# Where a residual sum, a top-k step and the last output tiles stand in a fused two-layer kernel

### Which function is being tuned?

```python
# x: (2, 1024, 256)
xn = layernorm(x)
# layer 0: 32 query heads, 8 key/value heads of 64, window of 64 keys; feed-forward 256 -> 704 -> 256
x = x + attn0(xn, w_qkv, w_out, q_norm_w, k_norm_w) + ffn0(xn, ...)
xn = layernorm(x)
# layer 1: 16 heads of 16, all 1024 keys, and a routed feed-forward
...
ctx = softmax(rope(Q) @ rope(K).T / 4) @ V
attn1 = ctx @ W_out + xn
weights = (xn @ W_r).squeeze(-1) + b_r
topk_vals, topk_idx = top_k(weights, 64)        # of 1024 tokens of each batch entry
...
x = x + attn1 + ffn1
```

### What does the change do?

In layer 0, VectorE makes the low part at the head of the slot, ahead of the residual sum. In the ranking, the free slot of the 16 moves from the last place (`r == 15`) to the fourth (`r == 3`, a `g == 1` slot); the steps behind it come one slot later. The last pair of tiles keeps the old places. At the end of layer 1, the last item's context is normalised by VectorE straight from PSUM, without ScalarE's copy; the last turns and their copies go by pairs of tiles (VectorE and ScalarE in turn) in place of fours; the last two output tiles have a bank of their own each, and are summed and stored singly. The outputs of the two singles go to `y_z`.

```diff
--- before.py
+++ after.py
@@ -157,8 +157,9 @@
 
 def ranking(s):
 
-    i, m = divmod(s - 3 * G - 6, 2 * G)
-    return (i, m) if 0 <= i < NI and m < CAP // 4 - 1 else (None, None)
+    i, r = divmod(s - 3 * G - 6, 2 * G)
+    pause = 3 if i < NI - 1 else 2 * G - 1
+    return (i, r - (r > pause)) if 0 <= i < NI and r != pause else (None, None)
 
 
 def wait(eng, sem, count):
@@ -606,6 +607,13 @@
 
             for s in TIMES:
                 g = s % G
+                n, k, ok = at(s, LAG_O)
+                b = k % 2
+                if ok:
+                    dve.wait_ge(s_["act_at"], n * G + k + 1)
+                    wait(dve, s_["pe_W"], n * G + k - 1)
+                    dve.tensor_tensor(atl[:, b, :, :, :].rearrange("p a h q -> p h a q"), atv,
+                                      ath[:, b, :, :, :].rearrange("p a h q -> p h a q"), ALU.subtract).then_inc(s_["dve_al"], 1)
                 n = s // G - 2
                 if g == 1 and 0 <= n < NT:
 
@@ -614,13 +622,6 @@
                     dve.wait_ge(xc_ld[par], n // 2 * 16 + 16)
                     dve.scalar_tensor_tensor(xc[:, par, :], ob[:, 0:D], 1.0 / (WS * VS), xc[:, par, :], ALU.mult, ALU.add
                                              ).then_inc(s_["dve_x1"], 1)
-                n, k, ok = at(s, LAG_O)
-                b = k % 2
-                if ok:
-                    dve.wait_ge(s_["act_at"], n * G + k + 1)
-                    wait(dve, s_["pe_W"], n * G + k - 1)
-                    dve.tensor_tensor(atl[:, b, :, :, :].rearrange("p a h q -> p h a q"), atv,
-                                      ath[:, b, :, :, :].rearrange("p a h q -> p h a q"), ALU.subtract).then_inc(s_["dve_al"], 1)
                 n, k, ok = at(s, LAG_A)
                 b = k % 2
                 if ok:
@@ -1173,8 +1174,10 @@
         sc = ps("sc1", [P, NSC, S // 2])
         acc = ps("acc", [P, S // 2])
         y_b = [mx[:, j // 2, j % 2 * (S // 2):(j % 2 + 1) * (S // 2)] for j in range(NI // 2)]
+        y_z = [mx[:, 1, S // 2:S // 2 + D], acc[:, 0:D]]
         y_a = [mx[:, i % 3 // 2, i % 3 % 2 * (S // 2):i % 3 % 2 * (S // 2) + D] for i in range(NI)]
-        turned = [mx[:, 1, S // 2:S], mx[:, 1, S // 2:S], sc[:, 0, :], sc[:, 1, :]]
+        turned = [mx[:, 1, S // 2:S], mx[:, 1, S // 2:S]]
+        last = [sc[:, 0, 0:D], sc[:, 1, 0:D], sc[:, 2, 0:D], acc[:, 0:D]]
         sch = [sc[:, j, :].bitcast(F16) for j in range(NSC)]
 
         ld_w, ld_w1, ld_w2, ld_x1, st_ld = (sem(n) for n in "ld_w ld_w1 ld_w2 ld_x1 st_ld".split())
@@ -1239,12 +1242,16 @@
                     sp.dma_start(qt[row + r:row + r + 1, tile % 4, :],
                                  mrow[r * NI:(r + 1) * NI, t % 2, :]).then_inc(mr_st[t % 2], 16)
 
-            for j in range(NI // 2):
+            for j in range(NI // 2 - 1):
                 sp.wait_ge(s_["dve_y"], NI + j + 1)
                 sp.dma_start(out.rearrange("(i b p) d -> b p i d", b=B, p=P)[1, :, 2 * j:2 * j + 2, :],
                              ysb_b[:, 2 * j:2 * j + 2, :]).then_inc(y_st[j], 16)
+            for i in (NI - 2, NI - 1):
+                n = TILES[NI + i]
+                sp.wait_ge(s_["dve_y"], NI + i - 2)
+                sp.dma_start(out[n * P:(n + 1) * P, :], ysb_b[:, i, :]).then_inc(y_st[3], 16)
             for j in range(4):
-                sp.wait_ge(y_st[j], 16 * (NI // 4 + 1))
+                sp.wait_ge(y_st[j], 16 * (NI // 4 + 1 + j // 3))
 
 
         @block.scalar
@@ -1309,7 +1316,7 @@
                             act.wait_ge(s_["pe_sc"], SC["F", t - 2] + 1)
                         ev(acs[:, t % 2, :], acc[:, 0:D]).then_inc(s_["act_acc"], 1)
                     t = fold_at(c, u)
-                    if t is not None:
+                    if t is not None and t < ITEMS - 1:
                         k = SC["F", t]
                         act.wait_ge(s_["pe_sc"], k + 1)
                         wait(act, s_["pool_ctx"], t - 1)
@@ -1328,8 +1335,9 @@
                         act.wait_ge(ld_w, 16)
                         ev(wou_hi[:, :, :], wou_f, YS).then_inc(s_["wou_hi"], 1)
 
-            act.wait_ge(s_["pe_ct"], 4)
-            ev(ctt_b[:, 4:8, :], turned[3].rearrange("p (i t) -> p i t", i=4), YS * YS).then_inc(s_["act_ct"], 1)
+            for j in (1, 3):
+                act.wait_ge(s_["pe_ct"], 3 + j)
+                ev(ctt_b[:, 2 * j:2 * j + 2, :], last[j].rearrange("p (i t) -> p i t", i=2), YS * YS).then_inc(s_["act_ct"], 1)
 
 
         @block.vector
@@ -1439,21 +1447,29 @@
 
             t = ITEMS - 1
             b = t % 2
-            dve.wait_ge(s_["act_sc"], SC["F", t] + 1)
-            dve.reciprocal(rcs[:, b, :, :], ctf[:, b, :, :, D1]).then_inc(s_["dve_ctx"], 1)
+            folded = sc[:, SC["F", t] % NSC, 0:D].rearrange("p (j g e) -> p j g e", j=2, g=4)
+            dve.wait_ge(s_["pool_ctx"], t - 1)
+            dve.wait_ge(s_["pe_sc"], SC["F", t] + 1)
+            dve.reciprocal(rcs[:, b, :, :], folded[:, :, :, D1]).then_inc(s_["dve_ctx"], 1)
             dve.wait_ge(s_["dve_ctx"], 1)
             dve.tensor_tensor(ctxn[:, :, t * D1:(t + 1) * D1].rearrange("p (g j) e -> p j g e", j=2),
-                              ctf[:, b, :, :, 0:D1], rcs[:, b, :, :].unsqueeze(3).broadcast_to([P, 2, 4, D1]),
+                              folded[:, :, :, 0:D1], rcs[:, b, :, :].unsqueeze(3).broadcast_to([P, 2, 4, D1]),
                               ALU.mult).then_inc(s_["dve_ctx"], 1)
-            dve.wait_ge(s_["pe_ct"], 3)
-            dve.tensor_scalar(ctt_b[:, 0:4, :], turned[2].rearrange("p (i t) -> p i t", i=4), YS * YS, None, ALU.mult
-                              ).then_inc(s_["dve_ct"], 1)
-            for j in range(NI // 2):
+            for j in (0, 2):
+                dve.wait_ge(s_["pe_ct"], 3 + j)
+                dve.tensor_scalar(ctt_b[:, 2 * j:2 * j + 2, :], last[j].rearrange("p (i t) -> p i t", i=2), YS * YS, None,
+                                  ALU.mult).then_inc(s_["dve_ct"], 1)
+            for j in range(NI // 2 - 1):
                 two = x1s[:, TILES[NI + 2 * j]:TILES[NI + 2 * j] + B + 1:B, :]
                 dve.wait_ge(s_["pe_y"], NI + j + 1)
                 dve.wait_ge(s_["dve_y"], 2 * j + 2)
                 dve.scalar_tensor_tensor(ysb_b[:, 2 * j:2 * j + 2, :], y_b[j].rearrange("p (i d) -> p i d", i=2),
                                          1.0 / (YS * YS), two, ALU.mult, ALU.add).then_inc(s_["dve_y"], 1)
+            for i in (NI - 2, NI - 1):
+                dve.wait_ge(s_["pe_y"], NI + i - 2)
+                dve.wait_ge(s_["dve_y"], NI)
+                dve.scalar_tensor_tensor(ysb_b[:, i, :], y_z[i - NI + 2], 1.0 / (YS * YS), x1s[:, TILES[NI + i], :],
+                                         ALU.mult, ALU.add).then_inc(s_["dve_y"], 1)
 
 
         @block.gpsimd
@@ -1632,8 +1648,7 @@
                 if j == 1:
                     pe.wait_ge(s_["dve_ct"], 2)
                 for q in range(4):
-                    i, o = j % 2 * 4 + q, D + j // 2 * P
-                    ins = pe.transpose(turned[j][:, q * P:(q + 1) * P], ctxn[:, i, o:o + P], idf[:, :])
+                    ins = pe.transpose(turned[j][:, q * P:(q + 1) * P], ctxn[:, j * 4 + q, D:D + P], idf[:, :])
                 ins.then_inc(s_["pe_ct"], 1)
 
             def early(c, u):
@@ -1760,20 +1775,24 @@
                         ins.then_inc(s_["pe_mx"], 1)
                     mod(c, u)
 
-            pe.wait_ge(s_["act_sc"], len(SC))
+            pe.wait_ge(s_["act_sc"], len(SC) - 1)
             pe.wait_ge(s_["pool_ctx"], ITEMS - 1)
             pe.wait_ge(s_["dve_ctx"], 2)
-            for j in range(2, 4):
-                turned_by(j)
+            for j in range(4):
+                for q in range(2):
+                    ins = pe.transpose(last[j][:, q * P:(q + 1) * P], ctxn[:, 2 * j + q, D + P:D + 2 * P], idf[:, :])
+                ins.then_inc(s_["pe_ct"], 1)
             for i in range(NI):
                 if i == 0:
                     pe.wait_ge(ld_w, 16 * 2)
-                    pe.wait_ge(s_["dve_ct"], 5)
                     pe.wait_ge(s_["dve_y"], NI)
-                if i == 4:
-                    pe.wait_ge(s_["act_ct"], 1)
-                ins = pe.matmul(y_b[i // 2][:, i % 2 * D:(i % 2 + 1) * D], ctt_b[:, i, :], wou_1, start=True, stop=True)
-                if i % 2:
+                if i % 4 == 0:
+                    pe.wait_ge(s_["dve_ct"], 5 + i // 4)
+                if i % 4 == 2:
+                    pe.wait_ge(s_["act_ct"], 1 + i // 4)
+                to = y_b[i // 2][:, i % 2 * D:(i % 2 + 1) * D] if i < NI - 2 else y_z[i - NI + 2]
+                ins = pe.matmul(to, ctt_b[:, i, :], wou_1, start=True, stop=True)
+                if i % 2 or i == NI - 2:
                     ins.then_inc(s_["pe_y"], 1)
 
 
```

### Where does the old version spend its time?

How to read it: one execution, slowest core, us unless ns; L and a number is a source line. 1 busy time by engine, 2 the same in 40 slices (tenths; PEclk the granted TensorE clock), 3 DMA queues, 4 the chain that set the end, 5 groups by cost and what they waited for, 6 DMA issues and landing times. The chain is left out here.

```text
span 1048.3 us, 27413 instructions
## 1 busy us (share of the span) xinstructions
PE 1001.4 (96%) x8872; PEld 646.1 (62%) x8872; DVE 889.9 (85%) x1926; ACT 800.3 (76%) x2123; POOL 707.3 (67%) x984
## 2 busy tenths in 40 slices
PE   4899999999999999999999998999999999999997
PEld 2677888878878878878788776443333333333333
DVE  7988888888888888988988886889989898888882
ACT  4766777777777777777777674369999999998995
POOL 6898889889889888888887883424555563443231
PEclk9999999999999999999999999999999999999999
DMA  8111001011010000000000000500000000000001
GB/s 284 45 51 32 18 24 30 13 32 25 17 28 24 21 24 24 25 21 24 25 13 20 25 11 22 177 1 7 2 20 14 2 2 2 12 12 13 12 2 41
DMA packets 46528, 31.35 MB, mean 30 GB/s; under 512 B 27636, under 2 KB 44212, under 8 KB 46132
## 3 DMA queue, kind: packets, MB, share of 16 engines
q1 hardware_dynamic: 45732, 29.37, 9.6%
q10 hardware_dynamic: 656, 0.24, 0.1%
HBM read 18.36 MB, written 4.19 MB: 22 GB/s over the span
## 5 line engine op out<-in xcount | busy, mean ns | idle before, releaser
L1412 DVE TENSOR_REDUCE l_mxv<-l_mx 128x1 f32<-128x1024 f32 x256 | 300.8, 1219 | 36.1 <-PE l_mx L1682 32.6
L1289 ACT ACTIVATE l_prob<-l_sc 128x512 f32<-128x512 f32 x512 | 271.8, 609 | 15.2 <-PE l_sc L1694 13.4
L763 POOL TENSOR_TENSOR rm<-ss,half_neg 128x5 f32<-128x5 f32 x128 | 160.2, 1252 | 8.1 <-DVE ss L671 8.0
L772 POOL TENSOR_TENSOR t<-t 128x320 f32<-128x320 f32 x128 | 111.6, 872 | 75.2 <-DVE t L638 73.8
L1682 PE MATMUL l_mx<-l_kt,l_qt 48*128 48x512 f16 x512 | 154.0, 381 | 8.3 <-DVE l_mxv L1412 8.2
L1694 PE MATMUL l_sc<-l_qt,l_kt 50*128 50x512 f16 (+1 forms) x512 | 161.2, 382 | 0.1
L1663 PE MATMUL l_acc<-l_prob,qkv_all 128*17 128x256 f32 x2048 | 153.9, 384 | 0.0
L930 PEld LDWEIGHTS pv<-v,probs 128*128 128x128 f32 x1024 | 130.6, 191 | 10.4 <-issue 5.0
L930 PE MATMUL pv<-v,probs 128*128 128x65 f32 x1024 | 130.0, 270 | 0.9 <-ACT probs L519 0.9
L405 ACT ACTIVATE nat<-t 128x256 f16<-128x256 f32 (+1 forms) x256 | 79.2, 360 | 63.2 <-POOL t L790 62.1
L519 ACT ACTIVATE probs<-sc,neg_bound 128x512 f32<-128x512 f32 x128 | 87.9, 687 | 24.1 <-PE sc L960 20.8
(11 more groups left out here) (236 smaller groups left out, 2502.5 us busy)
## 6 DMA issues: line engine op xcount, KB each, us to landing
v<-v SPq DMA_DIRECT2D x240, 16.2 KB, 1.8
qkv_all<-w_qkv SPq DMA_DIRECT2D x3, 768.0 KB, 8.5
xn_all<-xs SPq DMA_DIRECT2D x16, 128.5 KB, 2.0
xa<-x SPq DMA_DIRECT2D x16, 128.0 KB, 2.4
qkv_all<-w_o SPq DMA_DIRECT2D x4, 512.0 KB, 4.8
xc<-x SPq DMA_DIRECT2D x16, 128.0 KB, 2.3
out<-xc SPq DMA_DIRECT2D x16, 128.0 KB, 1.9
l_wt<-w SPq DMA_DIRECT2D x2, 1024.0 KB, 5.9
```

Source lines behind the costliest of these rows:

```text
L763: return pool.tensor_tensor(dst, src, half_neg[:, 0:k], ALU.pow)
L772: pool.tensor_tensor(t1[:, b, :, :], t1[:, b, :, :], t2[:, :, :], ALU.add).then_inc(s_["pool_u"], 1)
L1289: act.activation(prob[:, (y * NI + u) % NPR, h * 512:(h + 1) * 512], sc[:, k % NSC, :], ACT.Exp, scale=D1 ** -0.5).then_inc(s_["act_sc"], 1)
L1412: dve.tensor_reduce(mxv[:, x % 2, u:u + 1], mx[:, MX[k] % 2, :], AX.X, ALU.max).then_inc(s_["dve_mx"], 1)
```

### How fast was the old version?

| | before |
|---|---|
| time, median of 3 runs | 1049.16 us (1048.11 to 1049.23) |
| the profiled execution: time | 1050.08 us |
| its span | 1048.3 us |
| granted TensorE clock | 0.995 |
| PE busy | 1001.4 us (96%) |
| DVE busy | 889.9 us (85%) |
| ACT busy | 800.3 us (76%) |
| POOL busy | 707.3 us (67%) |
| L622, DVE: low part `atl`, x128 | 423 ns each; 52.2 us idle before them, 50.4 us of it until `ath` of ACT |
| stores of 128 KB in layer 0 (`out<-xc`), x16 | 1.9 us from issue to landing |

### Did it help?

Run time stayed within half a per cent, down by 0.22%.

| | before | after |
|---|---|---|
| time, median of 20 runs each | 1049.88 us (1048.11 to 1053.63) | 1047.13 us (1046.61 to 1049.77) |
| ratio after / before | | 0.9978, 95% interval 0.9971 to 0.9985 |
| the profiled execution: time, span | 1050.08, 1048.3 us | 1049.42, 1047.6 us |
| granted TensorE clock in it | 0.995 | 0.995 |
| PE, DVE, ACT, POOL busy | 1001.4, 889.9, 800.3, 707.3 us | 1002.7, 891.2, 800.5, 708.1 us |

The kernel got faster by 0.22%, 2.3 us (1.6 to 3.0 by the interval); 5.2 us had been forecast. The busy times hardly moved and say nothing here.

The account below looks back on a forecast made before the run. The prediction took TensorE to bound layer 0 and one chain to set the end. Layer 0's 3.7 us and the end's 1.5 us summed to 5.2 us gained: 1044.0 us, range 1042.2 to 1046.4 us.

Parts of the forecast that it names:

- TensorE's waits for the low part: Layer 0, slots with a residual sum: low part starts about 0.34 us sooner, worth 0.29 us for each of 16 tiles.
- The pause in the ranking: Layer 0, every second tile: VectorE's slot gets 0.40 us shorter; with 0.29 us, 0.69 us in seven pairs, 4.8 us.
- The ranking's steps that come a slot later: Layer 0: replace steps where max steps stood, 0.06 us more in slots with feed-forward products; 0.7 to 1.5 us off.
- Layer 0 gives 3.7 us: Layer 0: 4.8 us from seven pairs of tiles, less 0.7 to 1.5 us for shifted replace steps, about 3.7 us.
- The end gives 1.5 us: End of the kernel, taken as one chain: normalising from PSUM, closed hole, shorter last sum and smaller last store, together 1.5 us.
- The normalising from PSUM: End of the kernel: drops the 0.28 us copy and its handover, 0.33 us.
- the closed hole ahead of the last products: End of the kernel: turning in pairs makes the first copy short, and the 0.39 us hole closes.
- The shorter last sum: End of the kernel: the last sum falls from 0.69 to about 0.42 us, 0.27 us.
- the smaller last store: End of the kernel: half the bytes in the last store, 2.66 us from last sum to end, should give 0.5 us.
- The strongest way to end slower: Layer 0: replace steps hold TensorE 0.3 us in three slots of seven pairs, 6.3 us, giving 1050.3 us; slower: chance 0.02.

### Why the forecast had the direction right and the size wrong

The main cause: the work that the pause took off VectorE stood behind the start of the chain that sets the pace, so taking it away was worth nothing. Layer 0 works in slots, 16 for a pair of token tiles. The heavy slot of a pair is the one in which VectorE makes both a residual sum and a ranking step; the pause takes the ranking step out of it. The forecast gave a pair 0.69 us, 0.40 of it for the pause. But the heavy slot and the next one add up to 8.44 to 8.47 us with the ranking step in the heavy slot and without it, in six of the seven pairs (8.25 to 8.28 in the first). The two end with a chain that starts with the rotation's product on VectorE and runs through four steps of GpSimd to ScalarE's exponential and its copy of the keys. TensorE waits for the exponential in the second slot, and its turning of the next queries but one starts 7.00 to 7.04 us after the product's end in these six pairs, with the ranking step and without it. The ranking step stands behind the product, off the chain. With work taken away ahead of the product, by a residual sum cut to 8 of its 256 columns, the product ended 0.23 us sooner and the two slots fell by 0.24 us, and the kernel took 1044.78 us (four runs) where the change gives 1047.13.

Point by point:

- TensorE's waits for the low part lie in the slots with a residual sum, two in a pair, and making the low part ahead of the sum removes them at no cost: right. With this part of the change alone the lighter of the two slots went from 5.44 to 5.11 us, layer 0 took 2.35 us less and the kernel took 1046.94 us, ratio 0.9972 (0.9960 to 0.9983). The forecast also said rightly that in the heavy slot this gain would pass into the wait for the query copies.
- The pause in the ranking makes the heavy slot 0.40 us shorter: this step failed. It took the wait that the profile shows for that slot, TensorE's for VectorE's query copies, for the whole limit. Measured in place of 0.40: 0.16 us in the heavy slot, where after that VectorE waits for ScalarE's copy of the keys, and 0.18 us lost in the next, where TensorE waits 0.17 us longer for the exponential. The waits at the end of the heavy slot that were to go only shrank, from 0.28 to 0.20 us.
- The ranking's steps that come a slot later cost 0.7 to 1.5 us: right in kind and size. Three slots of a pair got 0.06 to 0.07 us longer each, about 0.2 us a pair, where a replace step now stands in place of a max step. But with no gain from the pause to pay for it, the pause is a loss: alone it made layer 0 1.14 us longer. The kernel then took 1050.24 us, ratio 1.0009 (0.9998 to 1.0020), which by itself does not tell it from no change.
- Layer 0 gives 3.7 us: it gave 0.87, read in the traces between the same two instructions of TensorE (the marks; below too).
- The end gives 1.5 us: it gave 0.77; this step was mis-sized. The normalising from PSUM and the closed hole ahead of the last products, forecast at 0.33 us and at what is left of the 1.5, about 0.4, made the first store 0.68 us earlier. The shorter last sum (0.41 for 0.69 us, as forecast, and priced at 0.27) and the smaller last store (forecast at 0.5 us) were worth 0.1 us together: with the last two tiles again summed and stored as a pair the end took 9.78 us in place of 9.67, where it was 10.44 before. The stores leave no gap in the queue from the first to the last, so it is the start of the first one that counted here.
- The strongest way to end slower, replace steps that hold TensorE in tight slots, was at work, but at 0.2 us a pair and not at 0.9.

So the direction was right for a part of the reason only: what the kernel gained in layer 0 came from the low part's new place, and the pause, which carried most of the forecast, took away from it.

The parts sum to 0.87 + 0.77 = 1.64 us, at the near edge of the 1.6 to 3.0 us by the interval, and the two medians differ by 2.75 us. The granted clock goes far to explain the difference. Of the 25 runs of the kernel before that were timed with the experiments, 11 were granted a clock of 0.997 or 0.998, and their median is 1048.68 us; of the 20 of the changed kernel, 11 were, with 1047.02 us. That is 1.66 us. The kernel before had 14 runs at 0.995 or less, median 1050.98 us, the changed one 6, median 1048.80. Whether dips of the clock come less often because of the change, no run tells.

The same sorting agrees with the marks on the parts, though it was made afterwards and the runs are few. The pause alone has a median of 1049.87 us in six runs, 1.2 us over the kernel before (1.14 by the marks). The low part's new place alone has 1046.11 us in three, 2.6 us under it (2.35 by the marks) and 0.9 under the whole change. So leaving the pause out and keeping the rest should be faster than the change as it stands: 2.35 + 0.77 = 3.1 us by the marks in place of 1.64. That is an estimate; the two were not run together, and the medians of all runs, 1046.94 and 1047.13 us, don't tell the low part's new place alone from the whole change.

### What carries over to other kernels?

A wait at an engine's slot gives only what the next constraint leaves, so before work is moved off an engine, follow the chain that ends in that wait for two slots back and see whether the work stands ahead of its start or behind it; 0.40 us freed behind it was worth nothing here, 0.23 us ahead of it was worth 0.24. By that, the residual sum moved behind the rotation's product would be the next thing to try, for about the same 0.24 us a pair; it was not run. Measure slots from the bounding engine's own recurring instruction, in pairs, since what one slot gains the next can give back. At the end of a kernel look whether the store queue is full from the first store on; here the first store's start was worth 0.66 us and the size of the last sum and store 0.1.

### What was not expected of the hardware?

Four steps of GpSimd on 128x320 and 128x5 elements take 0.86, 0.79, 1.18 and 0.72 us, and the one with 5 elements in a row (the power for the norm) is the longest; from its start to the next step's it is 1.25 us. In the slots around the pause they are more than half of the chain that sets the pace, although POOL is busy for only 68% of the span and DVE for 85%.

The granted clock fell from full to half around 698 to 700 us in four of the seven profiled executions and not in the other three, although the work there is the same in all. TensorE had been busy for 5.73 of the 6 us up to 696 by the profile. In the changed kernel's trace its longest wait between 680 and 697 us was 0.31 us. The dip cost 1.55 us, almost all of the 1.64 us that the marks give the change, and the two profiled spans alone would have put the gain at 0.7 us.
